# Convolution sums of a graph network: from f32 weighted one-hots to weighted rows in three bf16 parts with plain bf16 one-hots

## What was changed

The gathered rows, not the one-hots, are multiplied by the weights. VectorE writes the weighted row in f32 (M, in the memory of V, which only the attention passes use); ScalarE copies it to bf16 (part 0); VectorE subtracts that part from M two groups later; ScalarE copies the rest to bf16 (part 1); VectorE subtracts again, four groups behind, into the third bf16 part. TensorE adds six bf16 products (two edge columns, three parts) with a plain bf16 one-hot in place of two f32 ones. The addition to ACC is six groups behind the one-hot, and the drain of each convolution pass on VectorE has six steps for one. GpSimd's gather waits for the weighing of the group 16 earlier, not for its sum. The one-hot is the one that the other passes use (L661), which reads a copy of the destinations made once in 16 groups.

```diff
--- before.py
+++ after.py
@@ -192,6 +192,8 @@
         H = oh_flat[:, 0:4 * 2 * D].rearrange("p (r s c) -> p r s c", s=2, c=D)
         RB = oh_flat[:, 8 * D:8 * D + 4 * 3 * ROW].bitcast(BF16).rearrange("p (r s k c) -> p r s k c", s=2, k=3, c=ROW)
         ZR = sb("ZR", [P, 4, 2, ROW])
+        M = V[:, :, :, :].rearrange("p r s c -> p (r s c)").rearrange("p (r s c) -> p r s c", r=8, c=D)
+        MB = oh_flat[:, 0:8 * 3 * D].bitcast(BF16).rearrange("p (r s k c) -> p r s k c", s=2, k=3, c=D)
         gid = V[:, :, :, :].rearrange("p r s c -> p (r s c)")[:, 0:NG]
         E8T = sb("E8T", [2 * D8, 4, P])
 
@@ -240,6 +242,8 @@
         mt_ready, v_ready, of_edge = sem("mt_ready"), sem("v_ready"), sem("of_edge")
         a_done, b_done, e_done, h_done = sem("a_done"), sem("b_done"), sem("e_done"), sem("h_done")
         rest_done = sem("rest_done")
+        weighed, part0, less_part0, part1 = sem("weighed"), sem("part0"), sem("less_part0"), sem("part1")
+        m_ready = sem("m_ready")
         shift_ready, arg_ready, p_ready = sem("shift_ready"), sem("arg_ready"), sem("p_ready")
         zr_ready, agg_ready, acc_done = sem("zr_ready"), sem("agg_ready"), sem("acc_done")
         oht_ready, pre_ready, r_ready = sem("oht_ready"), sem("pre_ready"), sem("r_ready")
@@ -252,7 +256,7 @@
 
         SHARED = {3: 0, 4: NG, 5: 2 * NG}
 
-        WINDOWS = {3: 0, 4: 2 * ITER + 1, 5: 3 * ITER + 1}
+        WINDOWS = {0: 0, 1: ITER, 2: 2 * ITER, 3: 3 * ITER, 4: 5 * ITER + 1, 5: 6 * ITER + 1}
 
         def upper(word):
 
@@ -386,7 +390,7 @@
 
             for n, (kind, kb) in enumerate(PLAN):
 
-                used, before_n, each, late = {GCN: (agg_ready, n * NG, 1, 0), ATT: (zr_ready, kb, 1, 0),
+                used, before_n, each, late = {GCN: (weighed, n * NG, 1, 0), ATT: (zr_ready, kb, 1, 0),
                                               MLP: (h_done, kb, 3, 2)}[kind]
                 pool.wait_ge(table_stored, 16 * (n + 1))
 
@@ -642,13 +646,22 @@
                 eb = SHARED.get(n)
                 sr = small_ring
 
-                def weighted_one_hot(g, q):
-
+                def weigh_row(g, q, r):
+
+                    need_rows(g, q)
+                    need(v, m_ready, g + (gb - 7))
+                    v.tensor_tensor(M[:, r, :, :], G[:, 2 * q:2 * q + 2, 0:D],
+                                    W[:, bass.ds(g * 2, 2)].unsqueeze(2).to_broadcast([P, 2, D]),
+                                    ALU.mult).then_inc(weighed, 1)
+
+                def less_first_part(g, r):
+                    v.wait_ge(part0, g + (gb + 1))
+                    v.tensor_tensor(M[:, r, :, :], M[:, r, :, :], MB[:, r, :, 0, :], ALU.subtract).then_inc(less_part0, 1)
+
+                def last_part(g, r):
+                    v.wait_ge(part1, g + (gb + 1))
                     need(v, agg_ready, g + (gb - 7))
-                    for c in range(2):
-                        at = bass.ds(g * 2 + c, 1)
-                        o = v.tensor_scalar(OH[:, q, c, :], iota, DL[:, at], W[:, at], ALU.is_equal, ALU.mult)
-                    o.then_inc(oh_ready, 1)
+                    v.tensor_tensor(MB[:, r, :, 2, :], M[:, r, :, :], MB[:, r, :, 1, :], ALU.subtract).then_inc(m_ready, 1)
 
                 def one_hot(g, u, q):
 
@@ -774,7 +787,7 @@
                     v.scalar_tensor_tensor(acc, acc, sr["corr"][:, r:r + 1], ps_a[r % 2][:, 0:ROW],
                                            ALU.mult, ALU.add).then_inc(acc_done, 1)
 
-                lag = {GCN: 1, ATT: 8, MLP: 7}[kind]
+                lag = {GCN: 6, ATT: 8, MLP: 7}[kind]
 
                 def step(u, i, t):
 
@@ -824,15 +837,18 @@
                             own_scores(g, u, u % 8)
                         go_on(largest)
                         return
+                    if live(4):
+                        last_part(g - 4, (u - 4) % 8)
+                    if live(2):
+                        less_first_part(g - 2, (u - 2) % 8)
                     if live(0):
-                        weighted_one_hot(g, u % 8)
+                        one_hot(g, u, u % 8)
+                        weigh_row(g, u, u % 8)
                     if live(lag):
                         add_up(g - lag, (u - lag) % 8, t[u - lag + LAG])
 
                 def windows(i):
 
-                    if kind == GCN:
-                        return
                     last = isinstance(i, int) and i == ITER
                     need(v, oh_ready, i * BODY + gb)
                     if not last:
@@ -1184,6 +1200,27 @@
 
                 steps(a, body, 5)
 
+            def gcn_pass(n):
+                gb = n * NG
+
+                def first_part(g, r):
+                    a.wait_ge(weighed, g + (gb + 1))
+                    need(a, agg_ready, g + (gb - 7))
+                    a.activation(MB[:, r, :, 0, :], M[:, r, :, :], ACT.Copy).then_inc(part0, 1)
+
+                def second_part(g, r):
+                    a.wait_ge(less_part0, g + (gb + 1))
+                    a.activation(MB[:, r, :, 1, :], M[:, r, :, :], ACT.Copy).then_inc(part1, 1)
+
+                def body(u, i):
+                    for u in range(BODY) if u is None else [u]:
+                        if not isinstance(i, int) or i < ITER:
+                            first_part(i * BODY + u, u % 8)
+                        if not isinstance(i, int) or 0 <= BODY * i + u - 2 < NG:
+                            second_part(i * BODY + (u - 2), (u - 2) % 8)
+
+                steps(a, body, 2)
+
             def mlp_pass(n):
                 kb, eb = PLAN[n][1], SHARED[n]
 
@@ -1219,6 +1256,7 @@
                 nodes_fn(ACT.Tanh)
                 nodes_fn(ACT.Sqrt)
                 nodes_fn(ACT.Ln)
+                gcn_pass(layer)
             nodes_fn(ACT.Sqrt)
             nodes_fn(ACT.Sqrt)
             nodes_fn(ACT.Tanh)
@@ -1278,16 +1316,19 @@
                     o = pe.matmul(ps_a[r % 2][:, 0:w], OH[:, q, c, :], parts[c], start=c == 0, stop=c == 1)
                 o.then_inc(agg_ready, 1)
 
-            def need_rows(g, q, n):
-                pe.wait_ge(gathered[q], (g - q) * (32 // BODY) + (32 * (n * ITER + 1)))
-
             def gcn_pass(n):
+                def part_sums(g, r):
+                    pe.wait_ge(m_ready, g + (n * NG + 1))
+                    need(pe, acc_done, g + (n * NG - 1))
+                    for c in range(2):
+                        for k in range(3):
+                            o = pe.matmul(ps_a[r % 2][:, 0:D], OHB[:, r, c, :], MB[:, r, c, k, :],
+                                          start=c == 0 and k == 0, stop=c == 1 and k == 2)
+                    o.then_inc(agg_ready, 1)
+
                 def body(u, i):
                     for u in range(BODY) if u is None else [u]:
-                        g = i * BODY + u
-                        pe.wait_ge(oh_ready, g + (n * NG + 1))
-                        need_rows(g, u, n)
-                        sums(g, u % 8, u % 2, n, [G[:, 2 * u + c, 0:D] for c in range(2)], D)
+                        part_sums(i * BODY + u, u % 8)
 
                 steps(pe, body, 0)
 
```

## The program it belongs to

```python
for i in range(L):                       # L = 3
    mv = proj(mobius_matvec(W[i], h, c), c)
    h = proj(mobius_add(mv, hyp_bias, c), c)
    ht = logmap0(h, c)
    msgs = edge_weight[:, None] * ht[edge_col]
    agg = jax.ops.segment_sum(msgs, edge_row, num_segments=N_NODES)
    h = proj(expmap0(agg, c), c)
```

## Where the time went without the edit

| | |
|---|---|
| time, median of three | 15453.09 us (15452.43 to 15455.31) |
| the profiled execution's own time, its span | 15465.53 us, 15463.7 us |
| busy in the span: PE, DVE, ACT, POOL | 56%, 56%, 23%, 71% |
| largest links of the chain that ended last | PE matmul L1278 19%, POOL scatter L383 9%, PE matmul L1377 7%, DVE one-hot L650 7% |
| mean of one gather (L402) over the whole kernel, count | 951 ns, 9984 |
| 4600 to 5000 us, inside the second convolution pass | POOL 320 gathers; busy PE 174.33, DVE 139.27, ACT 0.00, POOL 302.32 us |
| 8900 to 9300 us, inside the first attention pass | POOL 303 gathers; busy PE 332.43, DVE 329.79, ACT 274.23, POOL 289.12 us |
| 12600 to 13000 us, inside the perceptron pass | POOL 310 gathers; busy PE 391.85, DVE 280.22, ACT 82.28, POOL 294.35 us |
| granted TensorE clock, passes | 0.50 (of 2.4 GHz) |

### Profiler output for the unedited kernel

How to read it: one execution, slowest core, us unless ns; L and a number is a source line. 1 busy time by engine, 2 the same in 40 slices (tenths; PEclk the granted TensorE clock), 3 DMA queues, 4 the chain that set the end, 5 groups by cost and what they waited for, 6 DMA issues and landing times.

```text
span 15463.7 us, 291976 instructions
## 1 busy us (share of the span) xinstructions
PE 8637.6 (56%) x59810; PEld 7420.9 (48%) x59811; DVE 8652.3 (56%) x39780; ACT 3610.6 (23%) x12053; POOL 11022.5 (71%) x11556
## 2 busy tenths in 40 slices
PE   0000004444434444344444588888799999788887
PEld 0000003333333333333333577777677777677777
DVE  7860014444443333433333688888766676788888
ACT  1000000000000000000000366666322222566666
POOL 4777777777767777677777677777577777577776
PEclk9985555555555555555555555555555555555555
DMA  2101111111111111111111111111111111111111
GB/s 97 26 24 26 26 38 39 41 40 40 37 27 27 27 27 27 27 27 27 27 27 27 27 27 26 26 26 26 23 27 27 26 26 26 25 28 27 27 27 28
DMA packets 519468, 465.97 MB, mean 30 GB/s; under 512 B 301293, under 2 KB 326509, under 8 KB 517998
## 3 DMA queue, kind: packets, MB, share of 16 engines
q0 software_dynamic: 369664, 358.70, 12.0%
q1 hardware_dynamic: 149230, 102.35, 2.3%
HBM read 389.12 MB, written 65.20 MB: 29 GB/s over the span
## 4 chain that ended last, share of the span: by engine, by line
PE 37%; DVE 23%; issue 21%; POOL 10%; DVEq 6%; DMA 2%; ACT 1%; POOLq 0%; ACTq 0%; SPq 0%
PE bank L1278 19%; POOL packed L383 9%; PE bank L1377 7%; DVE OH L650 7%; PE bank L1379 3%; DVE r_gm L683 2%; PE bank L1317 2%; DMA G<-table,idx 2%; DVEq L633 2%; PE bank L1390 2%; DVE ACC L771 2%; PE bank L1328 2%; PE bank L1340 1%; DVE ACC L774 1%; PE bank L1370 1%
## 5 line engine op out<-in xcount | busy, mean ns | idle before, releaser
L402 POOL DMA_INDIRECT G<-table,idx x9984 | 9494.4, 951 | 3718.2 <-issue 2190.4
L1278 PE MATMUL bank<-G,OH 128*128 128x64 f32 x9984 | 2706.4, 428 | 4850.6 <-DVE OH L650 3935.5
L1278 PEld LDWEIGHTS bank<-G,OH 128*128 128x128 f32 x9984 | 2311.9, 322 | 5245.4 <-DVE OH L650 4254.7
L771 DVE TENSOR_TENSOR ACC<-ACC,bank 128x64 f32 (+1 forms) x3328 | 732.4, 220 | 3495.9 <-PE bank L1278 3493.7
L383 POOL DMA_INDIRECT packed<-Y,slab_pos x1568 | 1527.9, 974 | 670.8 <-issue 495.3
L650 DVE TENSOR_SCALAR OH<-const,DL,W 128x128 f32<-128x128 f32 x4992 | 1671.6, 380 | 406.3 <-PE bank L1278 269.8
L1278 PE MATMUL bank<-ZR,OH 128*128 128x65 f32 x6656 | 1765.4, 419 | 0.0
L1278 PEld LDWEIGHTS bank<-ZR,OH 128*128 128x128 f32 x6656 | 1623.8, 334 | 0.2
L1340 PE MATMUL bank<-ER,OHT 128*128 x9984 | 998.2, 174 | 696.0 <-DVE negm_lo L712 510.6
L1110 ACT ACTIVATE OHT<-bank 128x256 f32<-128x256 f32 x91 | 35.5, 390 | 5448.0 <-PE bank L1256 5446.6
L1340 PEld LDWEIGHTS bank<-ER,OHT 128*128 128x128 bf16 x9984 | 781.9, 104 | 1004.8 <-issue 867.9
(11 more groups left out here) (246 smaller groups left out, 14651.1 us busy)
## 6 DMA issues: line engine op xcount, KB each, us to landing
G<-table,idx POOLq DMA_INDIRECT x9984, 2.4
packed<-Y SPq DMA_DIRECT2D x42, 640.0 KB, 17.3
Z<-packed SPq DMA_DIRECT2D x104, 256.0 KB, 2.7
Y<-in_payload SPq DMA_DIRECT2D x98, 256.0 KB
packed<-Y,slab_pos POOLq DMA_INDIRECT x1568
table<-Y SPq DMA_DIRECT2D x6, 1690.0 KB, 5.5
idx<-SRC SPq DMA_DIRECT2D x624, 8.0 KB
X<-in_x SPq DMA_DIRECT2D x1, 1568.0 KB, 8.3
```

What stands on the lines that cost most here:

```text
L402: pool.indirect_dma_start(out=G[:, 2 * q + c, :], out_offset=None, in_=table, in_offset=bass.IndirectOffsetOnAxis(ap=idx[:, h, j:j + 1], a ...
L771: v.tensor_tensor(acc[:, 0:w], acc[:, 0:w], ps_a[r % 2][:, 0:w], ALU.add).then_inc(acc_done, 1)
L1278: o = pe.matmul(ps_a[r % 2][:, 0:w], OH[:, q, c, :], parts[c], start=c == 0, stop=c == 1)
```

## A guess before measuring

GpSimd's gathers were taken to set the convolution passes' pace. 15453 us before, plus 6 for drains and 15 for stretched gathers, gave about 15474, less a little without stretch: 15472 us predicted, 8 times in 10 between 15448 and 15515.

## On the chip

Change in run time: +0.84%.

The changed kernel takes 15590.6 us (median of 7 runs, 15560.56 to 15598.99) against 15453.22 us before (8 runs, 15451.41 to 15455.34). The ratio is 1.0084, with a 95% interval of 1.0072 to 1.0095: slower by 137 us. The forecast was 15472 us, and 15515 us the top of its range.

What follows compares the result with a forecast made beforehand.

Steps and rivals of the forecast that it cites:

- GpSimd sets the pace: Convolution passes: two gathers of 945 ns, each after 0.305 us idle, make 2.50 us per group; VectorE and TensorE stay under.
- The change therefore removes work that isn't on the path: Convolution passes: TensorE (1.09 us) and VectorE (0.90 us of each 2.50 us group) idle until the next rows land.
- Stretched gathers, taken as 3 ns each, 15 us: Gathers may stretch a little with a busier VectorE: 3 ns for each of 4992 gathers, 15 us.
- The other side that was named, VectorE's work slowing gathers and gaps by 12 ns each, 15520 us: VectorE's added work slows gathers and their gaps: 60 us, ending near 15520 us; slower by over 0.2% given 0.28.
- The drains, taken as 6 us: End of each convolution pass: weighing, two copies, two subtractions add 1.5 to 2 us, about 6 us for three passes.

Runs made afterwards that it cites:

- one of these runs: Changed kernel with one PSUM operand in all four new VectorE operations, subtractions taking zeros, plus a small PSUM copy of the weights: 15571.75 us, ratio 1.0076.

## Review

### Why the prediction was wrong

**The main cause.** The change is slower above all because it puts VectorE operations with two SBUF inputs into passes whose pace GpSimd's gathers set. A gather that starts while such an operation runs is held until it ends and takes 0.82 us from there, and where such operations follow each other without a pause, up to 1.83 us in all instead of 0.945. In the profiled executions the gathers of the three convolution passes took 98.5 us more (4824.0 against 4725.5 us), and the passes were longer by the same amount, 98.6 us, of the 101.9 us between those two executions. With the one-hot's destinations in PSUM, and nothing else changed, 89.7 us of these came back (15483 us in all); with PSUM operands in the one-hot and both subtractions (which then subtract zeros), as many operations and the same sizes, all of them did, and the kernel took 15468.1 us. The medians differ by 137 us; the other 35 us are in neither trace, see the end of this section.

**GpSimd sets the pace: right.** The forecast read a gather of 945 ns and a gap of 0.305 us, 2.50 us per group, and that VectorE's and TensorE's loads fit below. They do: after the change VectorE waits 459 us of a millisecond for rows, and the gap before a gather is still 0.305 us.

**"The change therefore removes work that isn't on the path": half right.** TensorE's part was (1.1 us per group down to 0.5 us, with no gain). The forecast then weighed VectorE's new operations by their durations alone, 1.5 us in 2.50 us. What costs is not how long they run but when, and where their operands lie: moving one operand to PSUM left the one-hot at 416 ns and took the cost away.

**Stretched gathers, taken as 3 ns each, 15 us: the step that failed.** The size came from a comparison of means, 950 ns in the perceptron pass against 945 ns. The measured stretch is 98.5 us in 4992 gathers, 20 ns each, and the mean hides its form: in the second and third pass 212 of 3328 gathers took over 0.96 us (8 before), in the first 260 of 1664 (63 before). With the measured stretch and the measured drains, the forecast's own sum is 15453 + 11 + 98.5 = 15563 us. The trace of the kernel before had the rule: in the attention passes all 339 gathers that started inside the one-hot (at least 50 ns after its start and over 150 ns before its end) were held, and the change brings that same one-hot into the convolution passes. Reading a few gathers above 1 us in the attention pass, and what VectorE did at their start, could have given it.

**The other side that was named, VectorE's work slowing gathers and gaps by 12 ns each, 15520 us: right in direction, too small.** It had no mechanism, and so no reason for its size. The gaps didn't grow at all.

**The first pass takes two thirds, 66 us.** There VectorE also unpacks edges, which stops its group work for 6.8 us per block from the jump to the end of the load (2.4 us in the other passes). It then works through several groups without a pause, and a gather can meet several holding operations in a row: 45 gathers of this pass took over 1.6 us, 43 of them through three operations, 0.7 us more than alone, and two through four (1.82 and 1.83 us). These 45 are held for 32 us together, nearly half of the 66. The old order had no such rows: each one-hot was followed by an addition that reads PSUM and waits for TensorE. Of its 63 gathers over 0.96 us in this pass 50 started beside a product of the unpacking, which both kernels have. A convolution loop without the load of tile numbers, 1.6 us shorter in its stop, lost 26 us of gather time in the first pass, but 1 and 10 us in the others: the stop is a part of the cause in the first pass, not a condition of it anywhere.

**The drains, taken as 6 us: 11.2 us,** 3.5 to 3.9 us per pass, by the stretches between the passes. The right term, sized at half.

**Could it have been ScalarE's new traffic? No.** With its copies doubled the kernel took 15532 us, less and not more.

**Open.** The profiled execution of the changed kernel (15567.4 us) lies with the lower of two groups of runs: three of the seven that make the median took 15561 to 15568 us, four took 15591 to 15599. The profiled execution of the kernel before (15465.5 us) lies 12 us above its median. So 23 us of the 137 are the step between the groups and 12 us are this offset, and no trace shows either. The variant with three PSUM operands has two groups as well (five runs from 15464 to 15468, four from 15491 to 15493). Group by group it is about 100 us faster than the changed kernel, so the gain is there in both, and the step is probably not made by the held gathers. A repeat of the changed kernel took 15572 to 15574 us three times and 15586 us once, so there may be more than two groups. Nor was it pursued why the attention passes, whose code the change doesn't touch, moved: the first is 10.1 us longer, the second 19.4 us shorter. In all profiled variants, too, the second is 10 to 18 us shorter than before.

### What to carry to other kernels

Where GpSimd's DMAs set the pace, look at the operands of what runs on VectorE beside them, not only at its busy share: a two-input operation that has one operand in PSUM ran as fast here (416 ns) and held no gather. A mean that moves by a per cent (945 to 953 ns) can be a few instructions that are 20 to 90% longer, so look for the longest ones and at what the other engines did at their start. And read experiments by stretch: one of these runs removed the whole loss in the stage under study and hid it in the total behind 110 us in another.

### What the runs showed of the hardware that was not expected

- The hold has sharp edges, but not the same everywhere. In the attention passes of the kernel before a gather was held by the one-hot if the one-hot had started about 50 to 270 ns before it; of those where it started 40 ns before it or less, or after it, nearly all took 939 to 954 ns. So a gather once begun goes on beside the same operation that would have held it. But in the first convolution pass of the changed kernel, where VectorE makes no pause, 44 gathers started within 5 ns of the start of the second subtraction, and all took 1.63 to 1.65 us (one of them 1.83). What sets the edge isn't known.
- Operations that read PSUM held no gather, but two tensor inputs in SBUF aren't needed for a hold. These counts take the gathers that started at least 50 ns after an operation's start and over 150 ns before its end. With the one-hot's destinations in PSUM 153 started so inside it in the second and third convolution pass, and the longest took 947 ns. In the attention passes of the kernel before 403 started so inside the 0.41 us reduction from PSUM, and the longest took 957 ns. In the perceptron pass an operation with one tensor input (the maximum with zero, L748 of the kernel before, f32 in SBUF to bf16 in SBUF, 0.22 us) held all 157 that started so inside it, by 27 ns on average.
- A loop's jump can be dear. VectorE stood 0.22 us after the jump back of a convolution loop and 2.7 us after that of an attention loop, whose program is longer. With a few more instructions ahead of it, the attention loop stood another 1.9 us a few instructions later. The Trainium skill, "Runtime: NRT & Kernel Launch", section "Instruction fetch mechanics", says that instructions come in blocks of 16 KiB, fetched in sequence, and that a taken branch out of the two blocks at hand waits for a fetch. That fits the first wait. The second would fit a fetch of the next block so soon after the jump, but that the position of the code causes it was not isolated: the run that had it also had one more PSUM operand and one more small copy in its convolution passes.
